# A two-pass attention block on one core: one side job per slot on each engine, queries and keys as two products, the second norm applied behind the FFN product

## The chip, the core and the metric

The kernel runs on one NeuronCore of a Trainium2 chip. Its engines work side by side, each through its own instruction list: TensorE (PE in the profile; PEld are its weight loads), VectorE (DVE), ScalarE (ACT), GpSimd (POOL) and SyncE (SP), which here issues every DMA. The metric is the device time of one launch, in microseconds.

## The reference, cut to what matters

```python
def attn(x, Wq, bq, Wk, bk, Wv, bv, Wo, bo):         # 32 sequences, T=256, C=128, 16 heads of 8
    q, k, v = heads(x @ Wq.T + bq), heads(x @ Wk.T + bk), heads(x @ Wv.T + bv)
    q, k = rope(q), rope(k)                          # first layer only
    p = softmax(q @ k.T / sqrt(8))
    return merge(p @ v) @ Wo.T + bo
def ffn(x): return x @ W.T + b + x @ (up_aux @ (lora_up @ (lora_down @ down_aux))).T
x = x + attn_a(layernorm(x));  x = x + ffn(layernorm(x))
x = x + attn_b(layernorm(x));  x = x + ffn(layernorm(x))   # attn_b: scaled ternary weights, no rope
```

## The kernel before

The work is 64 **turns**: one turn is one sequence in one of the two layers (turns 0 to 31 the first layer, 32 to 63 the second; in between the sequences lie in DRAM as `mid`). The engines run a software pipeline over **steps** (`FIRST` to `LAST`): in step c each engine does one stage of several turns at once, and an offset in the code says which (`n.has(2)` is turn c+2). A step has 16 **slots**, one for each head. The order on each engine is written out by hand, by tables that give each side job its slot; semaphores alone set the time.

In every slot TensorE does two main products. `key_major_scores` (L644, tile `ps_st`) makes the scores of turn c with keys in the partitions, and ScalarE takes the exponential of them from three PSUM banks (L445, `pt`). `token_major_scores` (L655, `ps_mx`) makes the scores of turn c+2 with tokens in the partitions, and VectorE takes their row maximum from two PSUM banks (L543, `mx`). So the product of a slot waits for VectorE's maximum of two slots ago (`mx_ok`) and for ScalarE's exponential of about three slots ago (`exp_ok`). The maxima, split in two bf16 parts (`mxp`, L549 and L553), are turned by TensorE (`mrow`, L693), copied by ScalarE and written by a DMA into two rows of `qs`, so that the key-major product subtracts them.

Beside these stand the side jobs: `times_v` (L668, `ps_pv`, eight quads in a step, each x8 by the profile's pairing of rows), and the small products of `small_product`, which share two PSUM banks (`ps_small`): `xnT` (transpose of the normalised input, L686), `qk` (queries and keys, L700), `mrow`, `x1nT` (transpose of the normalised residual, L707), `y` (the attention's output, L715), `v` (L721) and `z` (the FFN, L729). VectorE makes the normalised tiles itself: `xn` (L580) and `x1n` (L563), from statistics (L513, L520) and a power that GpSimd takes (`rstd1`, `rstd2`). Queries and keys are split into three bf16 parts by GpSimd (job `splits`, L369 to L372, after ScalarE's `qk_out` and, in the first layer, GpSimd's `rope`).

SyncE's jobs in a step stand in `SP_ORDER`: `parts` writes the split parts to DRAM; `rows` writes `mrow` into `qs` and loads x (`xa`, or `xr` for the residual; 256 KB every step, of alternating kind); `sums` fetches the softmax sums (`rs`) out of `o_sb`, and every other step stores a pair of finished turns; `stacks` reads the parts back as `qs` and `ks`, 1152 KB in four DMAs; `reciprocals` sends VectorE's reciprocals (`rinv`) to DRAM (`rsum_dram`), waits until they are there, and issues the broadcast `rb` that GpSimd's `norm` (L381, `ctxn`) needs before `y`.

Of the kernel before, what the change touches and what calls it, by code (L numbers as in the profile page):

```python
# [26 lines left out]
FIRST, LAST = -5, TURNS + 3  # L27
# [3 lines left out]
SEGMENTS = [(FIRST, 11, False), (6, 20, True), (26, 11, False), (37, 20, True), (57, 11, False)]  # L31
# [4 lines left out]
PE_AT = {"z": 0, "xnT": 1, "mrow": 3, "q": 5, "k": 5, "x1nT": 9, "y0": 12, "y1": 12, "v": 13}  # L36
ACT_AT = {"xnT": 3, "o_sb": 3, "mrow": 3, "x1nT": 9, "v": 13}
DVE_AT = {"var2": 2, "mxp1": 0, "mxp2": 1, "x2": 1, "st1_0": 2, "st1_1": 3, "var1": 4, "x1n_0": 5, "x1n_1": 6,
          "xn_0": 7, "xn_1": 8, "recip": 10, "x1": 12, "st2_0": 14, "st2_1": 15}

QK_OUT_AT = [{(0, 0): 5, (1, 0): 6, (0, 1): 7, (1, 1): 7, (0, 2): 9, (1, 2): 9},
             {(0, 0): 6, (1, 0): 7, (0, 1): 8, (1, 1): 9}]

QUADS_AT = {(0, 0): 6, (0, 1): 7, (1, 0): 9, (1, 1): 10, (2, 0): 14, (2, 1): 17, (3, 0): 18, (3, 1): 19}
POOL_ORDER = ["splits", "rstd2", "rstd1", "norm", "x1b", "xb", "rope"]
SP_ORDER = ["parts", "rows", "sums", "stacks", "reciprocals"]
# [68 lines left out]
def build(nc, io, out):  # L115
# [4 lines left out]
    with ctx:  # L120
# [30 lines left out]
        half_neg = sb("half_neg", [128, TT])  # L151

# [11 lines left out]
        part = sb("part", [128, 2, PARTS, T], BF16)  # L164
# [3 lines left out]
        mxp = sb("mxp", [128, TT, 2, H], BF16)  # L168
# [12 lines left out]
        x1n = sb("x1n", [128, TT, C])  # L181
        x1nT = sb("x1nT", [128, T])
        st1 = sb("st1", [128, TT, 6])
        mv1 = sb("mv1", [128, TT, 2])
        ve1 = sb("ve1", [128, TT])
# [25 lines left out]
        stats1, ve1_ok, rstd1_ok, xn_ok = sem("stats1"), sem("ve1_ok"), sem("rstd1_ok"), sem("xn_ok")  # L211
        xnT_ps, xnT_ok = sem("xnT_ps"), sem("xnT_ok")
        qk_ps, qk_ok, rope_a, rope_ok = sem("qk_ps"), sem("qk_ok"), sem("rope_a"), sem("rope_ok")
# [10 lines left out]
        stats2, ve2_ok, rstd2_ok, x1n_ok = sem("stats2"), sem("ve2_ok"), sem("rstd2_ok"), sem("x1n_ok")  # L224
        x1nT_ps, x1nT_ok = sem("x1nT_ps"), sem("x1nT_ok")
# [4 lines left out]
        SMALL = {"z": (-4, x2_ok), "xnT": (4, xnT_ok), "mrow": (1, mrow_ok), "qk": (4, qk_ok),  # L230
                 "x1nT": (-3, x1nT_ok), "y": (-2, x1_ok), "v": (1, v_ok)}
        ORDER = sorted(SMALL, key=lambda name: PE_AT[{"qk": "q", "y": "y0"}.get(name, name)])

        def small(n, name):

            return ps_small[:, (n.c + ORDER.index(name)) % 2]

        def small_bank_free(eng, n, name):

            for at in range(ORDER.index(name) - 2, -3 * len(ORDER), -2):  # L240
                off, reader = SMALL[ORDER[at % len(ORDER)]]
                off += at // len(ORDER)
                if n.has(off):
                    return reach(eng, reader, n, 1, off + 1)

        block = ctx.enter_context(nc.Block())

        N_CONST = 16 * (len(PACKS) - 1)
        N_FIXED = 10
# [11 lines left out]
        def _(sp):  # L261
# [12 lines left out]
            def step(n, job):  # L274
                if job == "parts" and n.has(3):

                    reach_all(sp, n, (parts_ok, 1, 4, 0), (stacks_in, STACKS, 3, 0))
                    sp.dma_start(parts_dram[n.ring(3, 2)].rearrange("w s p t -> p (w s) t"),
                                 part[:, :, :, :].rearrange("p w s t -> p (w s) t")).then_inc(parts_out, 16)
                if job == "rows":  # L280
# [3 lines left out]
                    load_xa, load_xr = n.c % 2 == 0 and n.has(6), n.c % 2 and n.has(-1)  # L284
# [3 lines left out]
                    if load_xa:  # L288
                        waits += [(xa_in, 8, 6, 0), (xn_ok, 1, 4, 0)]
                        if n.second(6):  # L290
                            waits += [(x2_out, 8, 8 - HALF, 0)]
                    if load_xr:
                        waits += [(xr_in, 8, -1, 0), (xb_ok, 1, -3, 0)]
# [3 lines left out]
                    if load_xa:  # L297
                        load_x(n, 6, xa, xa_in)
                    if load_xr:
                        load_x(n, -1, xr, xr_in)  # L300
# [18 lines left out]
                if job == "stacks" and n.has(3):  # L319

                    reach_all(sp, n,
                              (parts_out, 16, 4, 0),
                              (st_ps, 16, 0, 0))
# [293 lines left out]
        def _(pe):  # L617
# [55 lines left out]
            def small_product(n, name, pieces):  # L673
# [144 lines left out]
```

## Time and profile before

| | |
|---|---|
| time of the runs | median 1192.06 us (1186.48 to 1192.37, 3 runs) |
| profiled execution, its own time | 1188.72 us |
| its span | 1186.9 us |
| busy: PE, DVE, ACT, POOL | 92%, 86%, 70%, 54% of the span |
| mean granted TensorE clock | 0.981 |

The busy share of PE overstates it: matmuls are pipelined, and a pair that starts every 0.22 us is shown as 0.38 us long. The distance from one start to the next is the better measure.

### The profile page before, as it was taken

The page shows a single profiled execution, that of the slowest core. Times are in us where ns is not written, and L with a number is a line of the kernel's source. Part 1 is how long each engine was busy: PE and PEld are TensorE (multiplying, and loading weights), DVE is VectorE, ACT ScalarE, POOL GpSimd, SP SyncE. Part 2 cuts the span into 40 slices and gives each one's busy share as a digit, 9 for nine tenths or more (in the row PEclk, how much of TensorE's full clock was granted, in tenths as well). Part 3 has the DMA queues.
Part 4 walks back from the last instruction along what each step waited for, and adds up shares of the span by engine and source line. Part 5 has one row for each costly group of instructions (what it writes and reads, how often), then busy time and mean ns, then how long its engine had stood idle before and what let it go on. Part 6 is the DMA issues. An engine that isn't in the chain of part 4 may idle for free.

```text
span 1186.9 us, 30549 instructions
## 1 busy us (share of the span) xinstructions
PE 1093.3 (92%) x9866; PEld 625.7 (53%) x9866; DVE 1018.6 (86%) x2248; ACT 833.4 (70%) x1729; POOL 640.3 (54%) x654
## 2 busy tenths in 40 slices
PE   2699999999999999999999999999999999999894
PEld 1255555555555555555555555555555555555453
DVE  2777898898999999989999999999999999998642
ACT  2266777777787777777777777777777777777571
POOL 6456767767776776776434533443453344344222
PEclk9998999999999999999999999999999999999886
DMA  3434444454454445444444444444454444444311
GB/s 115 123 100 121 137 133 127 134 138 120 129 146 132 128 130 142 124 131 138 139 131 137 139 126 126 133 139 128 129 140 122 128 135 136 129 131 136 96 37 39
DMA packets 141696, 148.55 MB, mean 125 GB/s; under 512 B 23474, under 2 KB 123954, under 8 KB 132274
## 3 DMA queue, kind: packets, MB, share of 16 engines
q1 hardware_dynamic: 141626, 147.65, 43.9%
q8 instruction: 40, 0.66, 0.2%
q14 instruction: 30, 0.25, 0.1%
HBM read 110.92 MB, written 34.60 MB: 123 GB/s over the span
## 4 chain that ended last, share of the span: by engine, by line
PE 47%; DVE 20%; DMA 13%; issue 8%; SPq 7%; POOL 2%; ACT 2%; DVEq 1%; ACTq 0%; POOLq 0%
PE ps_mx L655 12%; PE ps_st L644 11%; PE ps_pv L668 11%; DMA ks<-parts_dram 11%; DVE mx L543 10%; DVE x1n L563 6%; PE ps_small L700 4%; PE ps_small L715 3%; DVE xn L580 3%; SPq L329 2%; PE ps_small L729 1%; SPq L314 1%; PE ps_small L721 1%; SPq L325 1%; PE ps_small L686 1%
## 5 line engine op out<-in xcount | busy, mean ns | idle before, releaser
L543 DVE TENSOR_REDUCE mx<-ps_mx 128x2 f32<-128x512 f32 x1024 | 689.1, 684 | 113.9 <-PE ps_mx L655 104.0
L445 ACT ACTIVATE pt<-ps_st 128x512 f32<-128x512 f32 x1024 | 591.6, 598 | 268.8 <-PE ps_st L644 260.2
L655 PE MATMUL ps_mx<-ks,qs 72*128 72x256 bf16 x2048 | 405.3, 280 | 50.6 <-DMA ks<-parts_dram 27.8
L644 PE MATMUL ps_st<-qs,ks 74*128 74x256 bf16 x2048 | 399.8, 277 | 0.1
L668 PE MATMUL ps_pv<-pt,vpad 128*32 128x256 f32 x4096 | 330.4, 395 | 0.2
L644 PEld LDWEIGHTS ps_st<-qs,ks 74*128 74x128 bf16 x2048 | 158.4, 98 | 229.4 <-ACT pt L445 162.7
L655 PEld LDWEIGHTS ps_mx<-ks,qs 72*128 72x128 bf16 x2048 | 182.8, 99 | 135.8 <-DVE mx L543 75.3
L361 POOL TENSOR_TENSOR rstd<-ve,half_neg 128x2 f32<-128x2 f32 x64 | 44.9, 701 | 295.0 <-DVE ve L523 294.9
L668 PEld LDWEIGHTS ps_pv<-pt,vpad 128*32 128x32 f32 x4096 | 81.2, 108 | 109.2 <-issue 100.8
L563 DVE TENSOR_SCALAR x1n<-x,mv,rstd 128x128 f32<-128x128 f32 x128 | 122.2, 958 | 4.1 <-POOL rstd L361 4.1
L376 POOL TENSOR_TENSOR rstd<-ve,half_neg 128x2 f32<-128x2 f32 x64 | 44.3, 692 | 120.2 <-DVE ve L523 114.8
L369 POOL TENSOR_TENSOR part<-qk,part 128x512 bf16<-128x512 f32 x64 | 74.0, 1157 | 48.9 <-ACT part L430 46.3
L381 POOL TENSOR_TENSOR ctxn<-o_sb,rb 128x512 f32<-128x512 f32 x64 | 81.7, 1276 | 9.4 <-DMA rb<-rsum_dram 9.4
L580 DVE TENSOR_SCALAR xn<-xa,mv,rstd 128x128 f32<-128x128 f32 x128 | 74.5, 584 | 11.0 <-POOL rstd L376 11.0
L372 POOL TENSOR_TENSOR part<-rest,part 128x512 bf16<-128x512 f32 x64 | 74.0, 1157 | 5.0
L370 POOL TENSOR_TENSOR rest<-qk,part 128x512 f32<-128x512 f32 x64 | 74.0, 1157 | 0.0
L400 POOL TENSOR_TENSOR qk_cos<-qk_raw,pack_second 128x512 f32<-128x512 f32 x32 | 42.1, 1314 | 58.3 <-ACT qk_swap L435 58.3
L715 PE MATMUL ps_small<-pack_second,ctxn 128*128 128x128 f32 x512 | 69.3, 279 | 4.1 <-POOL ctxn L381 4.1
L715 PEld LDWEIGHTS ps_small<-pack_second,ctxn 128*128 128x128 f32 x512 | 63.6, 195 | 5.6 <-issue 3.7
L435 ACT ACTIVATE qk_swap<-ps_small,pack_first 64x256 f32<-64x256 f32 x128 | 53.1, 463 | 1.5
L394 POOL TENSOR_TENSOR x1b<-x,pack_rows 128x256 f32<-128x256 f32 x64 | 46.6, 728 | 0.0
L389 POOL TENSOR_TENSOR xb<-xr,pack_rows 128x256 f32<-128x256 f32 x64 | 46.5, 726 | 0.0
(58 smaller groups left out, 1002.5 us busy)
## 6 DMA issues: line engine op xcount, KB each, us to landing
qs<-parts_dram SPq DMA_DIRECT2D x64, 576.0 KB
ks<-parts_dram SPq DMA_DIRECT2D x192, 192.0 KB
parts_dram<-part SPq DMA_DIRECT2D x64, 384.0 KB, 4.8
rb<-rsum_dram SPq DMA_DIRECT2D x128, 128.0 KB
xa<-in_x SPq DMA_DIRECT2D x16, 256.0 KB, 2.8
xr<-in_x SPq DMA_DIRECT2D x16, 256.0 KB, 2.9
mid<-x SPq DMA_DIRECT2D x16, 256.0 KB, 2.3
xa<-mid SPq DMA_DIRECT2D x16, 256.0 KB, 3.0
```

Source lines behind the costliest of these rows:

```text
L369: nc.gpsimd.tensor_tensor(part[:, :, 1], now, part[:, :, 0], ALU.subtract)
L370: nc.gpsimd.tensor_tensor(rest[:, :, :], now, part[:, :, 0], ALU.subtract).then_inc(rest_ok, 1)
L372: nc.gpsimd.tensor_tensor(part[:, :, 2], rest[:, :, :], part[:, :, 1], ALU.subtract).then_inc(parts_ok, 1)
L381: nc.gpsimd.tensor_tensor(ctxn[:, :, :], o_sb[:, n.ring(-2, 2)], rb[:, :, :], ALU.mult).then_inc(norm_ok, 1)
L445: nc.scalar.activation(pt[:, u, h % 4], ps_st[:, ST_BANK[h]], ACT.Exp, scale=float(D) ** -0.5).then_inc(exp_ok, 1)
L543: nc.vector.tensor_reduce(mx[:, n.ring(2, 2), :, h], ps_mx[:, h % 2], AX, ALU.max, negate=True).then_inc(mx_ok, 1)
L563: last = nc.vector.tensor_scalar(x1n[:, i], x1[:, i], mv2[:, i, 0:1], rstd2[:, i:i + 1], ALU.subtract, ALU.mult)
L580: last = nc.vector.tensor_scalar(xn[:, i], xa_now[:, i], mv1[:, i, 0:1], rstd1[:, i:i + 1], ALU.subtract, ALU.mult)
L644: last = mm(ps_st[:, ST_BANK[h], s], ks[0:KALL, r, h, s * 128:s * 128 + 128], qs[0:KALL, r, h, :], start=True, stop=True)
L655: last = mm(ps_mx[:, h % 2, i], qs[0:KMAX, r, h, i * 128:i * 128 + 128], ks[0:KMAX, r, h, :], start=True, stop=True)
L668: last = mm(ps_pv[32 * j:32 * j + 32, r], vpad[:, n.ring(off, 2), s, i, r * 4 + j, :], pt[:, u, j, s], start=(i == 0 and s == 0), stop=(i ...
L715: last = mm(bank[:, i * C:i * C + C], ctxn[:, r, i * 128:i * 128 + 128], woP[a][r], start=(r == 0), stop=(r == 1))
```

## The change

- **Slots.** The tables give each engine at most one side job in a slot, with few exceptions (`x1T` beside a quad in slot 0). Small products no longer alternate between two banks by their order: each has its own bank of the two (`SMALL`).
- **q and k** are two products, in slots 4 and 9, with semaphores of their own, and everything up to them (statistics, `xn`, `xnT`, q, k, rope) runs one step further ahead; `splits` and `parts` too. `FIRST` is -6, `part` has two buffers, `vpad` four.
- **xn** goes from VectorE to ScalarE, as an activation with `scale=rstd1` and `bias=mr1`; VectorE makes `nm1` (minus the mean) and GpSimd `mr1 = nm1 * rstd1`.
- **The FFN** runs on the raw residual `x1`: at the start TensorE takes the mean over the input channels out of `wfT`, so that the product is indifferent to the row mean; `x1n` is gone, `x1` itself is transposed (`x1T`), and `x2 = z * rstd2 + x1b` in two pieces of 128 columns follows one step earlier than before.
- **GpSimd** does `rstd2` and `x1b` first in a step; **SyncE** starts a step with `stacks`, then `sums`, and only then `parts` and `rows`.
- `mxp` is 128 columns wide (zeros behind the first 32), so the `mrow` product loads 128 columns of weights.

```diff
-FIRST, LAST = -5, TURNS + 3
+FIRST, LAST = -6, TURNS + 3
-PE_AT = {"z": 0, "xnT": 1, "mrow": 3, "q": 5, "k": 5, "x1nT": 9, "y0": 12, "y1": 12, "v": 13}
+PE_AT = {"x1T": 0, "xnT": 1, "q": 4, "z": 5, "mrow": 8, "k": 9, "y0": 11, "y1": 12, "v": 15}
...
-POOL_ORDER = ["splits", "rstd2", "rstd1", "norm", "x1b", "xb", "rope"]
-SP_ORDER = ["parts", "rows", "sums", "stacks", "reciprocals"]
+POOL_ORDER = ["rstd2", "x1b", "splits", "rstd1", "norm", "xb", "rope"]
+SP_ORDER = ["stacks", "sums", "parts", "rows", "reciprocals"]
...
-        part = sb("part", [128, 2, PARTS, T], BF16)
+        part = sb("part", [128, 2, 2, PARTS, T], BF16)
-        vpad = sb("vpad", [128, 2, TT, 2, 8, 32])
+        vpad = sb("vpad", [128, 4, TT, 2, 8, 32])
...
+        SMALL = {"x1T": (-3, x1T_ok, 0), "q": (5, q_ok, 0), "mrow": (1, mrow_ok, 0), "y": (-2, x1_ok, 0),
+                 "xnT": (5, xnT_ok, 1), "z": (-3, x2_ok, 1), "k": (5, k_ok, 1), "v": (2, v_ok, 1)}
...
-                    reach_all(sp, n, (parts_ok, 1, 4, 0), (stacks_in, STACKS, 3, 0))
+                    reach_all(sp, n, (parts_ok, 1, 5, 0), (stacks_in, STACKS, 3, 0))
...
                     nc.gpsimd.tensor_tensor(rstd1[:, :], ve1[:, :], half_neg[:, :], ALU.pow).then_inc(rstd1_ok, 1)
+                    reach(pool, rstd1_ok, n, 1, 7)
+                    nc.gpsimd.tensor_tensor(mr1[:, :], nm1[:, :], rstd1[:, :], ALU.mult).then_inc(mr1_ok, 1)
...
+                            last = nc.scalar.activation(xn[:, i], xa[:, (n.c + 6) // 2 % 2, n.c % 2, i],
+                                                        ACT.Identity, scale=rstd1[:, i:i + 1], bias=mr1[:, i:i + 1])
...
+                nc.vector.tensor_tensor(wfT, wfT, ps_pv[:, 1, 0:128], ALU.subtract).then_inc(setup_dve, 1)
...
-                            last = nc.vector.tensor_scalar(x1n[:, i], x1[:, i], mv2[:, i, 0:1], rstd2[:, i:i + 1],
-                                                           ALU.subtract, ALU.mult)
...
-                            last = nc.vector.tensor_scalar(xn[:, i], xa_now[:, i], mv1[:, i, 0:1], rstd1[:, i:i + 1],
-                                                           ALU.subtract, ALU.mult)
...
-                        nc.vector.tensor_tensor(x2[:, (n.c - 4) // 2 % 2, n.c % 2], tiles(small(n, "z")),
-                                                x1b[:, :, :], ALU.add).then_inc(x2_ok, 1)
+                            last = nc.vector.scalar_tensor_tensor(
+                                x2[:, (n.c - 3) // 2 % 2, (n.c - 3) % 2, i], tiles(small("z"))[:, i],
+                                rstd2[:, i:i + 1], x1b[:, i], ALU.mult, ALU.add)
...
-                    for w in pieces:
-                        last = mm(bank[:, w * T:(w + 1) * T], (wqT, wkT)[w][a], xnT[:, n.ring(4, 4)], start=True, stop=True)
-                    done = qk_ps
+                if name == "q":
+                    reach(pe, xnT_ok, n, 1, 6)
+                    last = mm(bank[:, 0:T], wqT[a], xnT[:, n.ring(5, 4)], start=True, stop=True)
+                    done = q_ps
+                if name == "k":
+                    last = mm(bank[:, 0:T], wkT[a], xnT[:, n.ring(5, 4)], start=True, stop=True)
+                    done = k_ps
```

VectorE's order from the fifth maximum of a step on (L543 and L570 are the maximum, L520 and L544 the aggregated statistics), before:

```order
L520 BN_AGGR mv<-st 128x2 x2
L523 TENSOR_SCALAR ve<-mv 128x2
L543 TENSOR_REDUCE mx<-ps_mx 128x2
L563 TENSOR_SCALAR x1n<-x,mv,rstd 128x128
L543 TENSOR_REDUCE mx<-ps_mx 128x2
L563 TENSOR_SCALAR x1n<-x,mv,rstd 128x128
L543 TENSOR_REDUCE mx<-ps_mx 128x2
L580 TENSOR_SCALAR xn<-xa,mv,rstd 128x128
```

and in the changed kernel:

```order
L544 BN_AGGR mv<-st 128x2 x2
L549 TENSOR_SCALAR nm<-mv 128x2
L550 TENSOR_SCALAR ve<-mv 128x2
L570 TENSOR_REDUCE mx<-ps_mx 128x2
L624 SCALAR_TENSOR_TENSOR x<-ps_small,rstd,x1b 128x128
L570 TENSOR_REDUCE mx<-ps_mx 128x2
L624 SCALAR_TENSOR_TENSOR x<-ps_small,rstd,x1b 128x128
L570 TENSOR_REDUCE mx<-ps_mx 128x2 x4
```

The four normalising operations are gone from between the maxima; the two pieces of `x2` (L624) stand where `x1n` stood, and four maxima follow each other without anything between.

SyncE's order in one step in which finished turns are stored, from behind one broadcast `rb` to the next, before:

```order
L278 DMA parts_dram<-part 128x6x256
L296 DMA qs<-mrow 2x16x256
L271 DMA xr<-mid 128x4x128
L314 DMA rs<-o_sb 64x1x32 x2
L317 DMA out<-x 128x4x128
L325 DMA qs<-parts_dram 72x1x4096
L329 DMA ks<-parts_dram 24x1x4096 x3
L334 DMA rsum_dram<-rinv 128x32
L338 DMA rb<-rsum_dram 64x1x512 x2
```

and in the changed kernel:

```order
L331 DMA qs<-parts_dram 72x1x4096
L335 DMA ks<-parts_dram 24x1x4096 x3
L319 DMA rs<-o_sb 64x1x32 x2
L322 DMA mid<-x 128x4x128
L283 DMA parts_dram<-part 128x6x256
L301 DMA qs<-mrow 2x16x256
L276 DMA xa<-mid 128x4x128
L340 DMA rsum_dram<-rinv 128x32
L344 DMA rb<-rsum_dram 64x1x512 x2
```

The stacks (`qs`, `ks`) moved from just ahead of `rsum_dram` to the head of the step; the sums `rs` now stand right behind them, and `parts`, `mrow` and the load of x between the sums and `rsum_dram`.

## Rows read from the trace of the kernel before

**Rows 1.** The page's part 1: busy time, share of the span, instructions.

```profile
PE 1093.3 (92%) x9866; PEld 625.7 (53%) x9866; DVE 1018.6 (86%) x2248; ACT 833.4 (70%) x1729; POOL 640.3 (54%) x654
```

**Rows 2.** The view by windows: busy time of PE, PEld, DVE, ACT, POOL; clock; DMA.

```profile
200.00:300.00 100.00, 95.05 (x893) 54.71 (x890) 90.36 (x205) 76.26 (x162) 70.44 (x70) 1.00 0.47 131
600.00:700.00 100.00, 96.37 (x897) 54.84 (x894) 92.83 (x204) 74.66 (x153) 44.56 (x48) 1.00 0.49 137
1100.00:1150.00 50.00, 47.40 (x405) 25.18 (x403) 30.36 (x68) 30.17 (x61) 9.99 (x12) 0.83 0.22 63
```

**Rows 3.** ScalarE's copy of mrow: durations, first and last start.

```profile
L456 ACT ACTIVATE mrow<-ps_small x64: 357/359/374, 51.3 to 1142.2; 32x256 bf16<-32x256 f32 x64
```

**Rows 4.** TensorE's timeline in one step: start, duration, instructions.

```profile
700.54 0.38 PE L644 MATMUL ps_st<-qs,ks 74*128 74x256 bf16 x2
700.76 0.61 PE L729 MATMUL ps_small<-pack_first,x1nT 128*128 128x128 f32 x4
701.21 0.38 PE L655 MATMUL ps_mx<-ks,qs 72*128 72x256 bf16 x2
701.43 0.38 PE L644 MATMUL ps_st<-qs,ks 74*128 74x256 bf16 x2
701.65 0.38 PE L686 MATMUL ps_small<-pack_first,xn 128*128 128x128 f32 x2
701.87 0.38 PE L655 MATMUL ps_mx<-ks,qs 72*128 72x256 bf16 x2
702.18 0.64 PE L668 MATMUL ps_pv<-pt,vpad 128*32 128x256 f32 x8
702.75 0.39 PE L644 MATMUL ps_st<-qs,ks 74*128 74x256 bf16 x2
...
705.97 1.03 PE L700 MATMUL ps_small<-xnT,pack_second 128*128 128x256 f32 x4
706.84 0.38 PE L655 MATMUL ps_mx<-ks,qs 72*128 72x256 bf16 x2
...
709.98 0.38 PE L644 MATMUL ps_st<-qs,ks 74*128 74x256 bf16 x2
710.61 0.41 PE L707 MATMUL ps_small<-pack_first,x1n 128*128 128x128 f32 x2 [0.25 <-DVE x1n L563]
711.12 0.39 PE L655 MATMUL ps_mx<-ks,qs 72*128 72x256 bf16 x2
```

**Rows 5.** VectorE's groups by line: busy, mean ns; and x1n's shortest/median/longest.

```profile
L543 DVE TENSOR_REDUCE mx<-ps_mx 128x2 f32<-128x512 f32 x1024 | 689.1, 684 | 113.9 <-PE ps_mx L655 104.0
L563 DVE TENSOR_SCALAR x1n<-x,mv,rstd 128x128 f32<-128x128 f32 x128 | 122.2, 958 | 4.1 <-POOL rstd L361 4.1
L580 DVE TENSOR_SCALAR xn<-xa,mv,rstd 128x128 f32<-128x128 f32 x128 | 74.5, 584 | 11.0 <-POOL rstd L376 11.0
...
L563 DVE TENSOR_SCALAR x1n<-x,mv,rstd x128: 335/852/1433, 121.6 to 1180.7; 128x128 f32<-128x128 f32 x128
```

**Rows 6.** VectorE's two operations on mxp: shortest/median/longest ns.

```profile
L549 DVE CAST mxp<-mx x64: 166/172/1170, 48.8 to 1139.8; 128x32 bf16<-128x32 f32 x64
L553 DVE TENSOR_TENSOR mxp<-mx,mxp x64: 174/183/731, 50.0 to 1140.0; 128x32 bf16<-128x32 f32 x64
```

**Rows 7.** SyncE's timeline in the same step, and all 64 landings of `rsum_dram`.

```profile
707.15 1.18 SPq L314 DMA_DIRECT2D rs<-o_sb  x2
...
710.01 2.07 SPq L329 DMA_DIRECT2D ks<-parts_dram  x3
714.58 0.34 SPq L334 DMA_DIRECT2D rsum_dram<-rinv  x1
719.01 1.17 SPq L338 DMA_DIRECT2D rb<-rsum_dram  x2
...
DMA to landing us min/median/max: 1.4/4.0/7.1
```

**Rows 8.** GpSimd's timeline at the start: the fills of vpad.

```profile
0.91 3.52 POOL L354 MEMSET vpad<- 128x2048 f32 x9
```

More of the change, by code:

```diff
@@ L180, in build @@
         x1b = sb("x1b", [128, TT, C])
-        x1n = sb("x1n", [128, TT, C])
-        x1nT = sb("x1nT", [128, T])
+        x1T = sb("x1T", [128, T])
         st1 = sb("st1", [128, TT, 6])
         mv1 = sb("mv1", [128, TT, 2])
+        nm1 = sb("nm1", [128, TT])
+        mr1 = sb("mr1", [128, TT])
         ve1 = sb("ve1", [128, TT])
@@ L472, in step @@
+                        if n.second(5) and (w, lot) == (0, 1):
                             reach(act, parts_out, n, 16, 4)
                         last = qk_out(n, w, lot)
-                        if (w, lot) == list(QK_OUT_AT[n.second(4)])[-1]:
-                            last.then_inc(qk_ok, 1)
-                    if h == ACT_AT["x1nT"] and n.has(-3):
-                        reach(act, x1nT_ps, n, 1, -2)
-                        reach(act, z_ps, n, 1, -3)
-                        nc.scalar.activation(x1nT[:, :], small(n, "x1nT")[:, 0:T], ACT.Copy).then_inc(x1nT_ok, 1)
@@ L480, in step @@
-                    if h == ACT_AT["v"] and n.has(1):
-                        reach(act, v_ps, n, 1, 2)
-                        reach(act, pv_ps, n, 4, 0)
-                        scale = scal[:, 2:3] if n.second(1) else 1.0
-                        src = small(n, "v")[:, 0:TT * C].rearrange("p (s i h d) -> p s i h d", s=TT, i=2, h=8)
+                        if (w, lot + 1) not in QK_OUT_AT[n.second(5)]:
+                            last.then_inc((q_ok, k_ok)[w], 1)
+                    for i in range(TT):
+                        if h == ACT_AT[f"xn_{i}"] and n.has(6):
+                            if i == 0:
+                                reach(act, mr1_ok, n, 1, 7)
+                                reach(act, xnT_ps, n, 1, 6)
+                            last = nc.scalar.activation(xn[:, i], xa[:, (n.c + 6) // 2 % 2, n.c % 2, i],
+                                                        ACT.Identity, scale=rstd1[:, i:i + 1], bias=mr1[:, i:i + 1])
+                            if i == 1:
+                                last.then_inc(xn_ok, 1)
@@ new lines, in step @@
+                    if h == ACT_AT["x1T"] and n.has(-3):
+                        reach(act, x1T_ps, n, 1, -2)
+                        reach(act, z_ps, n, 1, -3)
+                        nc.scalar.activation(x1T[:, :], small("x1T")[:, 0:T], ACT.Copy).then_inc(x1T_ok, 1)
+                    if h == ACT_AT["v"] and n.has(2):
+                        reach(act, v_ps, n, 1, 3)
+                        reach(act, pv_ps, n, 4, -1)
+                        scale = scal[:, 2:3] if n.second(2) else 1.0
+                        src = small("v")[:, 0:TT * C].rearrange("p (s i h d) -> p s i h d", s=TT, i=2, h=8)
@@ L733, in small_product @@
                     last.then_inc(done, 1)
-            small_at = [("qk", (0,), PE_AT["q"]), ("qk", (1,), PE_AT["k"]), ("y", (0,), PE_AT["y0"]),
-                        ("y", (1,), PE_AT["y1"])]
-            small_at += [(name, (0, 1), PE_AT[name]) for name in ("z", "xnT", "mrow", "x1nT", "v")]
+            small_at = [("y", (0,), PE_AT["y0"]), ("y", (1,), PE_AT["y1"])]
+            small_at += [(name, (0, 1), PE_AT[name]) for name in ("q", "k", "z", "xnT", "mrow", "x1T", "v")]
             def step(n):
```

240 lines of the change are left out of this document (120 added, 120 removed).

## The prediction, on record before the run

> **What bounds the kernel now.** I read the page's busy shares first, then the windows, then the distance between steps, and last TensorE's timeline inside one step. The shares [rows 1] put TensorE first at 92% and VectorE next at 86%. The windows [rows 2] say that this is one long steady state: in 200 to 300 us (first layer) and 600 to 700 us (second layer) TensorE shows 95 and 96 us busy of 100, VectorE 90 and 93, ScalarE 76 and 75, GpSimd 70 and 45, and the granted clock is 1.00, the upper of the two levels (2.4 GHz). At the end (1100 to 1150 us) it is 0.83, so part of that stretch ran at the lower level (1.2 GHz). One step is one copy of mrow: 64 of them from 51.3 to 1142.2 us [rows 3] make (1142.2 - 51.3) / 63 = 17.32 us a step, in either layer.
>
> Is TensorE really full? Its busy rows overlap, so I count from start to start [rows 4]. A key-major pair holds the queue 0.22 us (701.43 to 701.65), a token-major pair 0.22 (701.21 to 701.43), or 0.31 when a quad follows it (701.87 to 702.18), a quad 0.57 (702.18 to 702.75), a product of four instructions 0.45 (z, 700.76 to 701.21; v has the same shape, and y is two such), a transpose 0.22 (701.65 to 701.87), q and k together 0.87 (705.97 to 706.84). A step has 16 slots x (0.22 + 0.22) = 7.04, 8 quads x (0.57 + 0.09, rounded to 0.67 with the start of the next pair) = 5.36, q and k 0.87, y 0.90, z and v 0.90, and xnT, x1nT and mrow 0.22 each, 0.66: together 15.7 us. So TensorE's own work is 15.7 of 17.32 us, and about 1.6 us of each step is waiting, which the long bars hide. The same rows show where: the x1nT transpose starts 0.63 us behind the pair ahead of it (709.98 to 710.61) where 0.22 would do, and the next token-major pair 0.51 behind it. That is 0.41 + 0.29 = 0.70 us, lost at slot 9 to VectorE. There VectorE is late because two normalising operations stand between its maxima [rows 5]: x1n takes 958 ns on average, with 335 the shortest and 1433 the longest, and xn 584. The rest, about 0.9 us, is small waits of token-major pairs for maxima and for the stacks.
>
> Why does one operation of 128x128 take 335 ns and again 1433? Its data and its engine are the same each time, so something beside it holds it up; I take this for GpSimd, whose elementwise work on SBUF fills 45 to 70% of the time [rows 2]. The Trainium skill (SBUF — State Buffer, Who interferes with whom) says that VectorE's tensor_scalar in a two-port mode and GpSimd exclude each other for a whole instruction, while a reduction never contends. The spread of x1n agrees with it, though these rows don't show what ran beside each.
>
> **The change, part by part.**
> *VectorE.* It has 92.83% x 17.32 = 16.1 us of work a step (second layer). Removed: x1n and xn, (122.2 + 74.5) / 64 = 3.07 us. Added: one 128x2 operation (nm1; the nearest row is the 0.17 us of the small mxp operations, [rows 6]); x2 as two pieces instead of one, between nothing and 0.34 us (the shortest x1n, a whole operation of that size); I take 0.25. What also grows is mxp: its two operations have medians of 0.17 and 0.18 us and maxima of 1.17 and 0.73 [rows 6]. They keep slots 0 and 1, but GpSimd now does rstd2, x1b and the splits at just that time, so I put both near 0.65, +1.0 us in all (bounds 0 and 1.6). Sum: 16.1 - 3.1 + 0.2 + 0.25 + 1.0 = 14.4 us, under TensorE's 15.7. It is also spread evenly: a maximum that starts every 0.6 us or so (684 ns in the rows, overlapping a little) and one extra of at most 0.65 behind it, against slots of 0.66 to 1.3 us on TensorE, which only asks for the maximum of two slots ago. Adding these up from slot 0, the maximum that the pair of slot 7 needs is ready about 0.1 us before it, and from there four maxima without extras give the slack back.
>
> *ScalarE.* 74.7 to 76.3% x 17.32 = 13.0 to 13.2 us; two activations of 128x128 come to it. Even at 1 us each it would stand at 15.2. I cost this at nothing.
>
> *GpSimd.* 70.4% x 17.32 = 12.2 us in the first layer, and one more 128x2 operation. In a step of 15.8 us that leaves about 3 us. Its rope ends behind the end of the step, which delays rstd2 and x1b; they are needed only for slot 5, some 5 us in. Nothing.
>
> *TensorE.* The work is the same: q and k keep their instructions, x1T is a transpose like x1nT, and mrow loads more weight columns in a place where another load runs beside matmuls. No small product waits for a bank read less than two or three slots ago except xnT (slot 1), which waits for ScalarE's copy of v out of slot 15: by the distances above about 0.8 us in time.
>
> *SyncE and the queue.* This is the part that could spoil it. At 710.01 us the three ks DMAs are issued for 2.07 us; rsum_dram follows at 714.58, and its landing lets rb go at 719.01 [rows 7], 4.4 us later, though the same write takes 1.4 us at the shortest. It lands when the stacks have landed, 6.9 us after their last issue ended. So whatever is queued behind the stacks pays for them. The Trainium skill (DMA: Bandwidth & Descriptors, Queues, rings and completion order) says the like: a semaphore's increment lands only after every earlier write of that DMA engine. By that rule the sums rs, which now follow the stacks at once, land late in every step.
>
> How late? If the stacks start with the step, their issue ends some 2.9 us in (qs like a third of ks, 0.7, and 2.07), and rs lands about 6.9 us behind that, at 9.8. The reciprocal stands in slot 10, which TensorE reaches at about 9.8 and VectorE at about 11. So rs is just in time. Then SyncE issues rsum_dram, now behind parts, mrow and x (landing between 1.4 us, alone, and 4.0, the median behind a queue, [rows 7]), and rb, 1.17 us of issue; then the next stacks. From one start of the stacks to the next: 9.8 + 0.4 for the reciprocal and its semaphores + 1.4 to 4.0 + 1.17 + 0.3 = 13.1 to 15.7 us. That fits into a step of 15.8, with little room. In return the ks DMAs, now issued 9.5 us into a step (700.54 in [rows 4] to 710.01), go out about 1 us into it, so the waits of the token-major pairs for them go.
>
> *Start and end.* The vpad fills, 3.52 us with eight small ones [rows 8], double, and GpSimd, ScalarE and now VectorE's set-up stand behind them: the first chain is 3 to 4 us later. At the end the last x2 no longer goes through x1n, a transpose and a copy behind rstd2, and one step of the drain is gone: 2 to 4 us earlier. Together nothing, +-3 us.
>
> **The sum.** I take 15.85 us a step: the 15.7 and 0.15 for waits that the even order leaves (bounds: nothing, and the 1.6 of today). From 17.32 that is 1.47 us over the 62 steps in which all 16 slots of both products are full (the last two of the 64 have no token-major product): 91 us. The profiled execution took 1188.7 us, so 1188.7 - 91 = 1098 us. The median of the runs before is 3.4 us above the profiled execution; with the same distance I predict **1100 us**.
>
> **The rivals.**
> 1. *The queue becomes the bound in part.* If parts, the store and the load of x hold rsum_dram for about 4.8 us, the cycle of the stacks is 9.8 + 0.4 + 4.8 + 1.5 = 16.5 us; total 1100 + 62 x (16.5 - 15.85) = 1140 us. For it: 4.0 as the median behind one queue, and more bytes ahead of it now. Against: the queue is not full, its share is 0.47 to 0.49 [rows 2]; of the about 8 us of transfers in a step, all but rb must run within the cycle, and the tail of the stacks leaves engines free.
> 2. *The same cycle decides against the change (slower).* rsum_dram's longest landing is 7.1 us [rows 7]. From 5.5 us on the cycle is longer than 17.32 us; at 6.2 it is 17.9, and the total 1192 + 62 x 0.6 = 1229 us. The landing row speaks for the mechanism, its median of 4.0 us against the size.
> 3. *VectorE stays late.* If the operations on mxp, the statistics and x2 meet GpSimd's work as x1n did, up to 1.0 us more than taken above, the early slots run late and half of the present 1.6 us stays: 16.5 us, 1140 us. Against it: the mean maximum of 684 ns [rows 5], 16 of the operations in a step, already holds whatever GpSimd does to it today, and GpSimd's work does not grow.
> 4. *It does nothing:* the 1.6 us were the wait for stacks or exponentials after all, and go elsewhere. Then about 1190. Against: the 0.70 us at slot 9 is read directly in [rows 4].
>
> **How the numbers follow.** Forecast 0.71 (1080 to 1120 us; the lower end is 15.7 us a step and an end that runs at the upper clock level, which 1100 to 1150 us did not); rival 1 0.12, rival 3 0.07, rival 2 0.06, rival 4 0.04. The likeliest gives 1100. For the range I go to 1150, which takes in rivals 1 and 3 as worked out, and leave out the far ends of all: 1080 to 1150. About half a per cent, 6 us, is what a measurement of this kernel can tell from no change. Faster by more than that: the forecast and rivals 1 and 3, 0.90. Within it: rival 4, 0.04. Slower: rival 2, 0.06.
>
> **What would show it.** Right: copies of mrow 15.7 to 16.0 us apart; TensorE's x1T transpose 0.22 us behind the pair ahead; VectorE's busy share near or below TensorE's with the maxima waiting for TensorE and not the reverse; mxp at 0.5 us or more; rs landed by about 10 us into the step; rb issued before the step's last key-major pair. Wrong: VectorE's reciprocal waiting for rs in most steps, SyncE's stacks starting later and later in the step (rivals 1 and 2); token-major pairs waiting for maxima in slots 2 to 8 (rival 3); a granted clock under 1.00 in the steady stretch.

## The result and the profile after

The changed kernel takes 1160.18 us in the median of 4 runs (1148.51 to 1178.97), against 1191.39 us (1186.48 to 1192.37, 4 runs) for the kernel before on the same chip. The ratio is 0.9655, 95% interval [0.9607, 0.9702]. Ratios here compare undisturbed runs, for the change those of 1148.51 and 1150.07 us; where a kernel's profiled execution was a disturbed one (sums first, VectorE's load put back, rb over 8 rows in both kernels), its waits and durations are read and not its span. It is faster, but by 3.5% where 7.7% was forecast, and its median is 60 us above the prediction. The profiled execution took 1148.51 us, 49 above it; its span is 1146.7 us.

The page's parts 1 and 4 after the change, busy times and the chain of work that ended last:

```profile
PE 1065.8 (93%) x9868; PEld 635.0 (55%) x9868; DVE 890.3 (78%) x2121; ACT 874.1 (76%) x1857; POOL 653.3 (57%) x728
...
PE 59%; DMA 24%; DVE 6%; issue 4%; ACT 2%; POOL 2%; SPq 2%; DVEq 0%; POOLq 0%; ACTq 0%
```

Before the change the chain was

```profile
PE 47%; DVE 20%; DMA 13%; issue 8%; SPq 7%; POOL 2%; ACT 2%; DVEq 1%; ACTq 0%; POOLq 0%
```

VectorE's busy share fell from 86% [rows 1] to 78%, and its share of the chain from 20% to 6%, as it should. The DMA's share rose: it is 24% of the chain, where it was 13% (11% for `ks`). The line behind it on the page puts 23% down to `rs<-o_sb`, the softmax sums. The view of waits (engine, line, what it waited for; us in total, times, longest) says the same from the side of the engines:

```profile
DVE rinv L596 <- DMA rs<-o_sb: 74.3, 50, 3.6
PE ps_mx L670 <- DVE mx L570: 39.6, 55, 2.8
```

VectorE's reciprocal waits for the sums in 50 of 64 steps, the maxima queue behind it, and TensorE's token-major pairs wait for the maxima. That is the first of the signs that the prediction named for "wrong". ScalarE's copy of mrow answers to [rows 3]:

```profile
L468 ACT ACTIVATE mrow<-ps_small x64: 357/357/373, 58.7 to 1109.9; 32x256 bf16<-32x256 f32 x64
```

A step is (1109.9 - 58.7) / 63 = 16.69 us, where 15.85 was forecast and 17.32 was before. One late step in the timeline, engines together (start, duration, instruction; in brackets the idle time ahead and who ended it):

```profile
776.27 1.17 SPq L344 DMA_DIRECT2D rb<-rsum_dram  x2
...
777.65 0.79 SPq L331 DMA_DIRECT2D qs<-parts_dram  x1
...
778.48 2.06 SPq L335 DMA_DIRECT2D ks<-parts_dram  x3
...
782.14 1.17 SPq L319 DMA_DIRECT2D rs<-o_sb  x2
...
789.58 0.38 PE L670 MATMUL ps_mx<-ks,qs 72*128 72x256 bf16 x2
...
791.01 0.35 DVE L596 RECIPROCAL rinv<-rs 128x32 f32<-128x32 f32 x1 [2.61 <-DMA rs<-o_sb]
...
791.39 0.34 SPq L340 DMA_DIRECT2D rsum_dram<-rinv  x1
...
791.97 0.39 PE L670 MATMUL ps_mx<-ks,qs 72*128 72x256 bf16 x2 [1.79 <-DVE mx L570]
...
792.86 1.16 SPq L344 DMA_DIRECT2D rb<-rsum_dram  x2
...
794.46 0.79 SPq L331 DMA_DIRECT2D qs<-parts_dram  x1
```

From one start of the stacks to the next (777.65 to 794.46) it is 16.81 us, and this is a closed ring: stacks start, 13.36 us until the sums have landed and the reciprocal runs, 0.38 to the write of `rsum_dram`, 1.47 until rb, 1.60 until the next stacks. No engine's work is in it but 0.35 us of VectorE. (The sums are issued 4.49 us behind the stacks, when ScalarE has copied `o_sb`; a run below shows that this is not what makes them late.) Between 200 and 1020 us the reciprocal waits for the sums in 37 steps; the medians of the four pieces over these (worked out from the timeline's starts) are 12.8, 0.4, 2.2 and 1.4 us. The shortest steps between 500 and 1000 us (twelve, by mrow's copies) are 15.77 to 15.80 us long, close to TensorE's own 15.7.

A few steps cost much more than their wait. A pair that waits, and windows of 10 us around it (the columns of [rows 2]):

```profile
180.41 0.61 PE L670 MATMUL ps_mx<-ks,qs 72*128 72x256 bf16 x2 [2.28 <-DVE mx L570]
...
600.00:700.00 100.00, 95.19 (x912) 57.04 (x911) 82.18 (x197) 77.47 (x165) 43.86 (x54) 0.98 0.53 138
...
170.00:180.00 10.00, 8.13 (x78) 5.38 (x75) 5.92 (x15) 8.80 (x19) 6.58 (x8) 1.00 0.57 143
180.00:190.00 10.00, 9.59 (x54) 4.96 (x54) 5.70 (x14) 3.79 (x10) 5.74 (x7) 0.51 0.37 105
190.00:200.00 10.00, 10.00 (x69) 5.25 (x68) 5.98 (x17) 5.87 (x11) 4.62 (x6) 0.64 0.41 113
```

TensorE idles for 1.9 us in the first small window (the pair waits 2.28 us for a maximum, which stood behind a reciprocal that waited 3.11 us for the sums), and in the next two the granted clock is 0.51 and 0.64: nearly all at the lower level, 1.2 GHz, with 54 and 69 rows of matmuls where the row of 600 to 700 us makes 91 in 10 us. Of 54 steps from 165 us on (from one x1T transpose to the next), seven are 18.9 to 20.8 us long; they hold 28.7 of the 51.9 us by which the 54 exceed 15.85 us each. In all seven the granted clock is under 1.00, 0.73 to 0.93 in the mean of a step. So the late sums cost twice, in waiting and in the clock that follows some of the waits.

### The profile page after: what moved, and what is told of

Its sections match the earlier page's. It is cut to its first block, busy times and chain, and to the rows that moved or that the text cites. A ratio compares the mean times of both kernels' runs of the same rounds, so it can differ in the third digit from the quotient of the medians.

```text
span 1146.7 us, 30618 instructions
## 1 busy us (share of the span) xinstructions
PE 1065.8 (93%) x9868; PEld 635.0 (55%) x9868; DVE 890.3 (78%) x2121; ACT 874.1 (76%) x1857; POOL 653.3 (57%) x728
## 4 chain that ended last, share of the span: by engine, by line
PE 59%; DMA 24%; DVE 6%; issue 4%; ACT 2%; POOL 2%; SPq 2%; DVEq 0%; POOLq 0%; ACTq 0%
DMA rs<-o_sb 23%; PE ps_pv L683 19%; PE ps_st L659 15%; PE ps_mx L670 15%; DVE mx L570 5%; PE ps_small L736 3%; PE ps_small L730 2%; ACT o_sb L473 2%; SPq L319 2%; PE ps_small L712 1%; PE ps_small L715 1%; PE ps_small L744 1%; PE ps_small L722 1%; PE ps_small L701 1%; DMA ks<-parts_dram 1%
## 5 line engine op out<-in xcount | busy, mean ns | idle before, releaser
L570 DVE TENSOR_REDUCE mx<-ps_mx 128x2 f32<-128x512 f32 x1024 | 688.5, 683 | 126.7 <-PE ps_mx L670 115.3
L457 ACT ACTIVATE pt<-ps_st 128x512 f32<-128x512 f32 x1024 | 606.5, 595 | 191.9 <-PE ps_st L659 180.0
L670 PEld LDWEIGHTS ps_mx<-ks,qs 72*128 72x128 bf16 x2048 | 190.9, 100 | 120.7 <-DVE mx L570 76.8
L393 POOL TENSOR_TENSOR ctxn<-o_sb,rb 128x512 f32<-128x512 f32 x64 | 81.5, 1274 | 11.2 <-DMA rb<-rsum_dram 10.6
L730 PE MATMUL ps_small<-pack_second,ctxn 128*128 128x128 f32 x512 | 78.7, 277 | 7.8 <-POOL ctxn L393 7.8
L596 DVE RECIPROCAL rinv<-rs 128x32 f32<-128x32 f32 x64 | 22.5, 351 | 74.5 <-DMA rs<-o_sb 74.3
L730 PEld LDWEIGHTS ps_small<-pack_second,ctxn 128*128 128x128 f32 x512 | 67.8, 193 | 9.7 <-issue 8.1
L494 ACT ACTIVATE xn<-xa,mr,rstd 128x128 f32<-128x128 f32 x128 | 61.8, 488 | 2.3 <-POOL mr L388 2.3
L447 ACT ACTIVATE qk_swap<-ps_small,pack_first 64x256 f32<-64x256 f32 x128 | 60.1, 469 | 3.0
L624 DVE SCALAR_TENSOR_TENSOR x<-ps_small,rstd,x1b 128x128 f32<-128x128 f32 x128 | 43.2, 341 | 13.6 <-PE ps_small L744 12.1
L580 DVE TENSOR_TENSOR mxp<-mx,mxp 128x32 bf16<-128x32 f32 x64 | 50.6, 790 | 0.0
```

Source lines behind the costliest of these rows:

```text
L393: nc.gpsimd.tensor_tensor(ctxn[:, :, :], o_sb[:, n.ring(-2, 2)], rb[:, :, :], ALU.mult).then_inc(norm_ok, 1)
L447: return nc.scalar.activation(qk_swap[to, w], src[of], ACT.Identity, bias=cols[0][of, w:w + 1])
L457: nc.scalar.activation(pt[:, u, h % 4], ps_st[:, ST_BANK[h]], ACT.Exp, scale=float(D) ** -0.5).then_inc(exp_ok, 1)
L494: last = nc.scalar.activation(xn[:, i], xa[:, (n.c + 6) // 2 % 2, n.c % 2, i], ACT.Identity, scale=rstd1[:, i:i + 1], bias=mr1[:, i:i + 1])
L570: nc.vector.tensor_reduce(mx[:, n.ring(2, 2), :, h], ps_mx[:, h % 2], AX, ALU.max, negate=True).then_inc(mx_ok, 1)
L670: last = mm(ps_mx[:, h % 2, i], qs[0:KMAX, r, h, i * 128:i * 128 + 128], ks[0:KMAX, r, h, :], start=True, stop=True)
```

## The experiments

At first two readings stood against each other: the sums are late because they stand behind the stacks *in one queue*, or because the *bytes* of the stacks are in the way, whichever queue the sums take.

**Sums on ScalarE's queue.**

```diff
                 if job == "sums":
-                        waits += [(rsum_in, 32, -1, 0), (o_ok, 1, 0, 0), (rinv_ok, 1, -1, 0)]
...
-                            sp.dma_start(rs[64 * i:64 * i + 64, :], o_sb[16 + i:128:32, n.ring(-1, 2)]
+                    if h == ACT_AT["o_sb"] + 1 and n.has(-1):
...
+                            nc.scalar.dma_start(rs[64 * i:64 * i + 64, :], o_sb[16 + i:128:32, n.ring(-1, 2)]
```

> The changed kernel with one edit: the two DMAs that fetch the sums (rs) are issued by ScalarE, one slot behind o_sb, on a queue that does not hold the stacks. Theory A (the sums stand behind the stacks; the cycle stacks, sums, reciprocal, rsum_dram, rb, stacks of about 16.5 us sets the step; long waits also lower the clock): rs lands some 2 to 3 us after its issue, VectorE's 74 us of waiting for rs fall under 10 us, the stacks start at the head of every step, mean distance of mrow copies from 16.68 to 15.8-15.9 us, granted clock back to 1.00 in the steady stretch; time 1093 to 1105 us. Theory B (the loss is VectorE itself, slowed by GpSimd in the early slots; the rs wait only fills time that would be lost anyway): the rs wait goes, token-major pairs wait elsewhere, and the time stays at 1135 to 1150 us. Theory C (all DMA engines are too busy with the stacks, whichever queue the sums are on): rs lands as late as now, 1145 us or more.

1175.47 us, ratio 0.9797 [0.9721, 0.9873], no better than the change itself. The sums stay late, on a queue with nothing else in it:

```profile
DVE rinv L596 <- DMA rs<-o_sb: 63.8, 48, 3.0
```

From stacks to reciprocal it is 13.2 us in the median of the steps that wait. The order in the queue is not it; this is what was expected of theory C.

**Sums ahead of the stacks.**

```diff
-SP_ORDER = ["stacks", "sums", "parts", "rows", "reciprocals"]
+SP_ORDER = ["sums", "stacks", "parts", "rows", "reciprocals"]
```

> The changed kernel with one edit: SyncE's order begins sums, stacks instead of stacks, sums, so the sums are ahead of the stacks in the same queue. Theory A: VectorE's wait for rs goes (under 10 us), but the stacks now start about 6 us into the step, behind o_sb, and land some 16 to 19 us in, against a use at 16.2: TensorE waits for the stacks instead, step 16 to 18 us, time 1110 to 1200 us. Theory B: about as now, 1140 to 1150 us, and the waits for rs gone. If nearly all of the late landing were something else than the stacks ahead (rb, or parts), rs would still land late.

1282.94 us in the median (1261.72 at best). The reciprocal no longer waits (4.3 us in 3 times), but the stacks, which now wait for `o_sb`, start late, and what stands behind them pays:

```profile
PE ps_st L659 <- DMA qs<-mrow: 80.4, 55, 2.8
...
PEld ps_st L659 <- DMA qs<-mrow: 48.4, 29, 3.0
```

SyncE waits 331.7 us for `rsum_dram` (64 times), where before the change it was 236.3 and after it 108.3. Whatever is behind the stacks waits for them, and here that is mrow, without which TensorE can't start its next key-major pair.

**Half of the stacks' bytes.**

```diff
+                    heads = H if n.c < 1 else H // 2
+                    w = heads * T
...
-                    sp.dma_start(qs[0:KMAX, n.ring(3, 4)],
+                    sp.dma_start(qs[0:KMAX, n.ring(3, 4), 0:heads],
...
-                        sp.dma_start(ks[a * PARTS * D:(a + 1) * PARTS * D, n.ring(3, 4)], k_rows
+                        sp.dma_start(ks[a * PARTS * D:(a + 1) * PARTS * D, n.ring(3, 4), 0:heads], k_rows
```

> The changed kernel with stacks of half the bytes: from the fifth turn on the four DMAs bring only heads 0 to 7 (576 KB instead of 1152 KB); heads 8 to 15 are computed from what the ring holds, so this part of the computation is left out, the number of instructions on the engines is the same. Theory A: rs lands 3 to 5 us earlier, the reciprocal never waits, step 15.8-15.9 us, time 1093 to 1105 us, clock 1.00. Theory B: no more than a few us faster than the changed kernel, 1135 to 1150 us. If rb ahead of the stacks or parts behind them were what holds rs up, rs would land less than 1.5 us earlier and the time would lie at 1120 to 1145 us.

1100.76 us, ratio 0.9230 [0.9194, 0.9266]. Steps are 15.85 us in the mean (16.68 after the change; here and below by the starts of mrow's copies between 200 and 1060 us), and the reciprocal hardly waits:

```profile
DVE rinv L598 <- DMA rs<-o_sb: 4.3, 3, 1.7
```

That is the forecast's step and time to the microsecond, once the sums are in time. The sums are issued no earlier here, 5.4 us behind the stacks' start in the median where it was 5.2: not their issue was late but their landing. So the lost time is the transfers', and engine work is as predicted.

**VectorE's load put back**, on top of the sums on ScalarE's queue, to price VectorE's relief:

```diff
+                    if h in (5, 6, 7, 8) and n.has(5):
+                        nc.vector.tensor_scalar(spare[:, n.c % 2, h - 5], ident, half_neg[:, 0:1], half_neg[:, 1:2],
+                                                ALU.subtract, ALU.mult)
```

> As e1_sums_on_act, plus four operations of VectorE that the kernel before had and this one has not: a tensor_scalar of 128x128 in SBUF with two scalars from SBUF, into a spare tile, one in each of slots 5, 6, 7 and 8, in steps with full work. It tells what the relief of VectorE was worth when the queue does not hide it. If the step before was long because of these operations: the step goes from about 15.8 to 16.5-17.3 us, time 1140 to 1190 us, and token-major pairs wait for maxima again. If the relief was worth little and the gain came from the earlier stacks: 1095 to 1115 us.

1164.9 us, ratio 0.9761 [0.9721, 0.9802], no slower than without the load (0.9797). It lies in the range expected if VectorE was the bound, but so does the kernel without the load, so this settles nothing: the reciprocal still waits for the sums 22 times, 29.6 us (48 times and 63.8 us without the load), and what a slower VectorE costs hides in part in these waits. The load had to be put back where the ring is no bound.

**VectorE's load put back where the stacks are halved** (the halved stacks and these four operations; the sums stay with SyncE):

> The kernel with stacks of half the heads in steady state (the scores of heads 8 to 15 are computed from stale stacks), and four more VectorE operations of 128x128 with two scalars in each step, which write to a spare tile: they put back about the VectorE time that the change took off. If the relief of VectorE is worth what the prediction gave it (TensorE waited for VectorE's maxima in the kernel before), the step rises from the 15.86 us of the half-stack kernel by 0.5 to 1.2 us, 1140 to 1180 us in all, with waits of ps_mx or mrow for VectorE. If VectorE is no bound even so, it stays at 1100 to 1112 us.

1154.53 us, ratio 0.9662 [0.9579, 0.9744]: 54 us slower than half stacks alone. Steps are 16.81 us in the mean, 0.95 more, for four operations of 476 ns. The chain of what ended last, which was 6% VectorE after the change and with half stacks alone:

```profile
PE 50%; DVE 34%; issue 11%; POOL 2%; DVEq 1%; DMA 1%; ACT 0%; SPq 0%; POOLq 0%; ACTq 0%
```

So VectorE did hold TensorE up, and taking work off it is worth some 54 us here.

**Half stacks in the kernel before** (the same edit):

> The kernel before, with stacks of half the heads in steady state (the scores of heads 8 to 15 are computed from stale stacks): 576 KB less in each step. If the 1.6 us of waiting in a step of the kernel before came from VectorE, as the prediction read it, it stays within 1165 to 1190 us. If it came from transfers that were late there too, and reached TensorE over VectorE, it falls to 1100 to 1125 us, and the change itself is worth little beyond what smaller transfers give.

1164.53 us, ratio 0.9743 [0.9667, 0.9819], just under the range for VectorE (1165 to 1190 us) and far above the other: most of the kernel before's waiting is not the stacks'. TensorE's waits for `ks`, before and with half stacks (in both the longest stands at the start):

```profile
PE ps_mx L655 <- DMA ks<-parts_dram: 27.8, 17, 14.4
...
PE ps_mx L657 <- DMA ks<-parts_dram: 16.3, 2, 15.0
```

Lighter transfers are worth about 30 us in all (2.6% of 1191), but little of it in the steady steps: these go from 17.28 to 17.17 us, some 7 us over 62 of them. Of the 19.2 us between the spans of the two profiled executions (1186.9 and 1167.7), 11 lie in the last three distances between copies of mrow, 55.7 us before and 44.8 here; the kernel before waits 2.4 us for `ks` in that stretch, at 1117 us, and its granted clock falls there ([rows 2], 1100 to 1150 us).

**What in the bytes?** In the windows of the changed kernel in which rb moves and little else yet (half a microsecond each, last columns clock, DMA share of 16 engines, GB/s; rb issued at 692.15, the stacks at 694.72):

```profile
694.10:694.60 0.50, 0.50 (x3) 0.44 (x4) 0.00 (x0) 0.00 (x0) 0.00 (x0) 0.50 0.25 98
694.60:695.10 0.50, 0.50 (x5) 0.50 (x4) 0.00 (x0) 0.43 (x1) 0.00 (x0) 0.50 0.25 82
695.10:695.60 0.50, 0.50 (x4) 0.38 (x4) 0.00 (x0) 0.24 (x2) 0.00 (x0) 0.50 0.23 90
```

The share is a quarter: four engines' worth of 16 carry rb, at 98 GB/s at best, which makes 2.7 us for its 256 KB. The source of rb has 4 rows, each read 16 times; `ks`, with 8 outer rows, and `qs`, with 24, follow at once. A third theory then: rb sits on a few engines that the stacks need too, the stacks' share there ends late, and the sums with it. The Trainium skill (DMA: Bandwidth & Descriptors, Why a DMA increments its semaphore by 16 and not by 1) states a rule by which this would be so: the engines that a transfer uses are the largest number up to 16 that divides the slowest dimension on both sides, the lowest-numbered ones. By that rule, as an estimate from the page, rb has 4 engines, a ks 8 and qs 12, and the first four carry all three; the sums, read from 4 rows of `o_sb`, would be on these four as well. The share of 0.25 agrees for rb; no window here holds a ks, a qs or the sums alone.

**rb over 16 source rows, and over 8.** The reciprocals are written several times in DRAM (r is 4, or 2), so that rb has more rows to read and the same bytes to move:

```diff
-                    sp.dma_start(rsum_dram, rinv[:, :]).then_inc(rinv_out, 16)
+                    for r in range(4):
+                        sp.dma_start(rsum_dram[:, r].rearrange("g (c n) -> g c n", n=32), rinv[:, :]).then_inc(rinv_out, 16)
...
-                        sp.dma_start(rb[i:128:2], back[i].unsqueeze(1).broadcast_to((4, 16, 512))
+                        sp.dma_start(rb[i:128:2], back[i].unsqueeze(1).broadcast_to((16, 4, 512))
```

> The changed kernel, with the reciprocal row sums written four times in DRAM (four transfers of 16 KB from rinv instead of one), so that each of the two rb transfers reads 16 source rows, each broadcast 4 times, in place of 4 rows, each broadcast 16 times. In the changed kernel the windows in which rb moves alone show a DMA share near 0.25, four of 16 engines, for 2 to 3 us just ahead of the stacks, and the tail of the stacks a share near 0.5 until rs lands. Theory D (the sums are late because a few of the 16 DMA engines carry most of the bytes, rb's among them): rb now moves at a share near 1 and is through in under 1.5 us, rs lands 1.5 to 2.5 us earlier in the step, VectorE's wait for rs falls from 74.3 us to under 25, the step goes from 16.7 to 15.8-16.1 us, about 1105 to 1125 us in all. Theory A' (the bytes in flight as a whole, or the chain of transfers rinv to rsum_dram to rb, set the cycle): the wait stays above 50 us and the time within 1140 to 1165; three more issues on SyncE could cost up to 0.5 us a step, 1180.

> The same with two copies: rb reads 8 rows, each broadcast 8 times. Theory D: half of the way, rb at a share near 0.5, rs lands 1 to 1.5 us earlier than in the changed kernel, the wait between 20 and 50 us, about 1115 to 1140 us. Theory A': 1140 to 1165 as before, with one more issue on SyncE.

1105.38 us, ratio 0.9256 [0.9184, 0.9329], and 1106.58 us, 0.9254 [0.9179, 0.9328]. Both reach what half the bytes gave, with all bytes moved and the whole computation done, and are the fastest complete versions of the study. A window in which rb moves and little else yet, with 8 rows and with 16, then for 16 rows the copies of mrow and the reciprocal's wait:

```profile
252.60:253.10 0.50, 0.50 (x8) 0.09 (x9) 0.47 (x4) 0.50 (x2) 0.50 (x1) 1.00 0.44 168
...
227.50:228.00 0.50, 0.50 (x8) 0.09 (x9) 0.47 (x4) 0.50 (x2) 0.50 (x1) 1.00 0.71 197
...
L469 ACT ACTIVATE mrow<-ps_small x64: 357/357/373, 58.7 to 1062.2; 32x256 bf16<-32x256 f32 x64
...
DVE rinv L597 <- DMA rs<-o_sb: 17.3, 18, 3.1
```

rb does move on more engines, though the share stays under what was expected: 0.40 to 0.44 with 8 rows (0.5 expected) and 0.38 to 0.71 with 16 (near 1). It is 15.93 us a step, and 17.3 us of waits where there were 74.3. In one of the steps that still wait, as above in the timeline:

```profile
659.29 1.22 SPq L345 DMA_DIRECT2D rb<-rsum_dram  x2
...
660.83 0.80 SPq L331 DMA_DIRECT2D qs<-parts_dram  x1
...
671.21 0.35 DVE L597 RECIPROCAL rinv<-rs 128x32 f32<-128x32 f32 x1 [1.64 <-DMA rs<-o_sb]
671.59 2.53 SPq L341 DMA_DIRECT2D rsum_dram<-rinv  x4
```

Stacks to reciprocal is 10.38 us, where it was 13.36. The three more writes cost SyncE 2.53 us of issue instead of 0.34, and the kernel is faster all the same. The wide-8 expectation, 1115 to 1140 us, was too cautious: half of the way is enough. In the steps that still wait the four pieces of the ring have medians of 11.8, 0.4, 2.6 and 1.5 us with 8 rows, and 10.6, 0.4, 3.8 and 1.4 with 16: 16.3 and 16.2 us, where it was 16.8. What 16 rows gain over 8 ahead of the reciprocal, the two more writes take back behind it. Most steps no longer wait at all.

**rb in the kernel before over 8 rows**, the same edit:

> The kernel before, with the reciprocal row sums written twice in DRAM and each rb transfer reading 8 rows, each broadcast 8 times, as in the wide-8 variant of the changed kernel. The kernel before with half stacks took 1164 us, so by theory D about 25 us of the kernel before are late sums: this one comes to 1160 to 1175 us, with few waits of VectorE for rs, and the rest of its waiting is VectorE's own. If wide rb gains nothing here (1183 to 1195), then the change alone made the transfers matter, and half stacks helped the kernel before in another way. If it comes to 1100 to 1125, the change itself is worth nothing and the engine spread everything.

1182.87 us, ratio 0.9978 [0.9937, 1.0019]: nothing. The expectation of a gain (1160 to 1175 us) was wrong. There rb is issued a median of 7.3 us ahead of the stacks (parts, mrow, x and the sums go between), after the change 1.4 us. So rb on few engines costs nothing that shows until the stacks follow it closely, and that the new order of SyncE's jobs brought.

**rb over 2 rows**, as a test in the other direction:

```diff
-                        sp.dma_start(rb[i:128:2], back[i].unsqueeze(1).broadcast_to((4, 16, 512))
+                        for j in range(2):
+                            sp.dma_start(rb[64 * j + i:64 * j + 64:2],
+                                         back[i, 2 * j:2 * j + 2].unsqueeze(1).broadcast_to((2, 16, 512))
```

> The changed kernel with each rb transfer cut into two of 2 source rows, each broadcast 16 times: the same 256 KB in a step, four issues in place of two. If the count of engines follows the slowest dimension, they go to 2 engines in place of 4, a DMA share near 0.13 for 4 to 6 us ahead of or beside the stacks, 128 KB in place of 64 KB on each of the two. Theory D: the sums land 2 to 4 us later than in the changed kernel, VectorE's wait for rs grows from 74.3 to over 150 us, the step from 16.7 to 18.5 to 20.5 us, 1260 to 1400 us in all. If the load of the few engines is not what holds the sums, the time stays within 1140 to 1180 us, and what the wide variants gained came from something else in them.

1301.03 us, ratio 1.1007 [1.0900, 1.1115]. rb alone by windows, and the wait:

```profile
319.30:319.80 0.50, 0.50 (x5) 0.50 (x4) 0.00 (x0) 0.45 (x1) 0.00 (x0) 0.50 0.13 49
319.80:320.30 0.50, 0.50 (x4) 0.38 (x4) 0.00 (x0) 0.24 (x2) 0.00 (x0) 0.50 0.13 49
...
DVE rinv L598 <- DMA rs<-o_sb: 151.9, 57, 5.2
```

An eighth of the engines, half the rate, twice the wait. The steps are 19.01 us in the mean, 2.3 more. Less than half of that is the load, though: stacks to reciprocal grew by 1.0 us, less than the 2 to 4 expected, and the two more issues put the stacks 1.0 us later behind rb. The granted clock between 200 and 1060 us is 0.91, after the change 0.99; what that adds is not shown. The median from stacks to reciprocal, over the steps in which it waits, falls with each doubling of the rows:

| source rows of each rb transfer | 2 | 4 (the change) | 8 | 16 |
|---|---|---|---|---|
| stacks' start to reciprocal, us | 13.8 | 12.8 | 11.8 | 10.6 |
| steps that wait, 200 to 1020 us | 40 | 37 | 16 | 12 |
| time, us | 1301 | 1160 | 1107 | 1105 |
| ratio to the kernel before | 1.1007 | 0.9655 | 0.9254 | 0.9256 |

## Why the prediction was off

**The step that failed** is "rs lands about 6.9 us behind that, at 9.8. So rs is just in time", and with it the cycle that "fits into a step of 15.8, with little room". The sums land 12.8 us behind the stacks' start (median), the cycle is 12.8 + 0.4 + 2.2 + 1.4 = 16.8 us where 13.1 to 15.7 was written. The 6.9 us were taken from a step in which rb had gone out long before: at 700.70 in that trace, and the first stack at 709.14, 8.4 us later ([rows 7] begin behind it). The new order puts rb, 2.7 us on four engines, directly ahead of them. The sum had counted rb's issue, 1.17 us, and none of its transfer: "all but rb must run within the cycle" left it out in so many words. 9.8 + 2.7 = 12.5, and a cycle of 15.8 to 18.4 us, would have said that the ring decides. By measurement, spreading rb over 16 rows takes 2.2 us of the missing 3.0 away (12.8 to 10.6); where the other 0.8 comes from is open. `parts`, which now goes out beside the end of the stacks and not ahead of them, may have to do with it, but no run moved it alone.

**Rival 1** had the right ring (16.5 us, 1140 us) with the wrong cause: parts, store and x were to hold `rsum_dram`. It lands in 1.4/2.1/3.4 us (shortest, median, longest), earlier than before (1.4/4.0/7.1), as the stacks are through by then. The sums are what is held. Its size came out by luck. (In rival 2 the landing from which the cycle exceeds 17.32 us is 5.6 us and not 5.5; nothing hangs on it.)

**The clock** was named as a sign and given no price. In the profiled execution 52 us lie above 15.85 us a step, and more than half of that in seven steps, all of them at the lower level for some of their time.

**TensorE's own work**, 15.7 us, was right: the shortest steady steps are 15.77 to 15.80 us, and x1T starts 0.22 us behind the pair ahead (794.87 to 795.09). **VectorE**, forecast at 14.4 us, works 14.0 (88.46 of the 100 us from 800 on in the wide-16 kernel, times 15.84 us). Its two mxp operations took

```profile
L576 DVE CAST mxp<-mx x64: 164/172/1133, 52.9 to 1104.4; 128x32 bf16<-128x32 f32 x64
L580 DVE TENSOR_TENSOR mxp<-mx,mxp x64: 181/1079/1186, 53.8 to 1104.6; 128x32 bf16<-128x32 f32 x64
```

in the median 0.17 and 1.08 us, 1.25 together where two of 0.65 were put: the growth was right in sum, all of it on the second one [rows 6]. **ScalarE** costs nothing: 83.1% of a step of 15.84 is 13.2 us, xn's two activations 0.49 us each. **Start and end** come to nothing: first mrow to start plus end to last mrow is 58.7 + 36.8 = 95.5 us, before 51.3 + 44.7 = 96.0.

**The source of the 1.6 us of waiting** was right in the main. With half stacks in both kernels the step goes from 17.17 to 15.85 us, 1.3 us: 81 of the 91 us expected, with the load of the stacks halved on both sides. VectorE's four operations alone put 0.95 us of it back, 54 us in the time. The other 0.4 us was not taken apart. The stacks themselves, whose waits the prediction had put with the small ones, are worth 0.11 us a step. Nearly all of the gain is had in the wide kernels; in the change as it stands the ring takes back some 48 us (4.0% of 1191, ratio 0.9655 against 0.9256).

What stays open is why some waits of about 2 us are followed by the lower clock and others are not, and how much of the spread of the change's runs (1149 to 1179 us) this makes: only one execution of it has a trace. That the stacks' own load on few engines could be spread as well was not tried.

## What to carry to other kernels

When jobs on a DMA queue change places, take each transfer's landing time only from a step in which the same transfer stands ahead of it, and add to the cycle the time of whatever now does: not its issue, but its bytes over the engines that it really uses. Read that count from the DMA share in a window in which it moves alone; a broadcast from 4 rows that shows 0.25 keeps a quarter of the engines busy, and one more copy of the source in DRAM was enough here to take it out of the way. Price a relief of one engine in a variant in which nothing else is the bound, or another bound will hide it.

## What was not expected of the hardware

A transfer of 256 KB moved at 49 GB/s at best from 2 source rows and 98 from 4, with a DMA share of 0.13 and 0.25: close to 24 GB/s for each engine in use. A queue of its own did not free the sums, two transfers of 8 KB, from the load of the stacks (13.2 us against 12.8). Behind one idle stretch of about 2 us the mean granted clock was 0.51 over the next 10 us and 0.64 over the 10 behind them.
